# Shifted attention: one split of q and k for all heads, spread by transfers, a second GpSimd addition in each second unit, and sequences that follow each other without a drain

## The edit

The setup block ends with the logarithms of the shift weights; the bias table is made in the main block, between the preparation of the first sequence and its first scores. q and k of all heads come from one projection to 128 partitions, are split once, stored to DRAM and read back by twelve transfers into the two stacks. In each second unit GpSimd also adds its two sums, and TensorE transposes the result with four transposes instead of eight matmuls. The hardware loop is gone: the units of all sequences are numbered through, and the transposition and projection of a sequence's context stand at steps 6 and 7 of the next sequence.

```diff
+def adds_both(g):
+    return g % 2 == 0
...
+        parts = sb("parts", [P, NPARTS, T], BF16)
+        psum_all = [sb(f"psum_all{k}", [P, T]) for k in R]
+        parts_dram = nc.dram_tensor("at0_parts_dram", (P, NPARTS, T), BF16, kind="Internal").ap()
...
             @block.sync
+                def distribute(k):
+                    sp.wait_ge(S["parts_made"], k + 1)
+                    if k >= 1:
+                        sp.wait_ge(S["stacks_in"], STACKS * k)
+                    sp.dma_start(parts_dram, parts[:, :, :]).then_inc(S["parts_stored"], 16)
+                    sp.wait_ge(S["parts_stored"], 16 * (k + 1))
+                    for first, kinds, stack in ((0, QPARTS, qS[k % 2][:, :, :]), (D, KPARTS, kS[k % 2][:, :, PAD0:])):
+                        for n, part in enumerate(kinds):
+                            src = parts_dram[first:first + D, part, :].rearrange("(h d) t -> d h t", d=DH0)
+                            sp.dma_start(stack[n * DH0:(n + 1) * DH0, :, :], src).then_inc(S["stacks_in"], 16)
+                load(0)
+                load(1)
+                distribute(0)
+                for i in range(B + 1):
+                    if i + 1 < B:
+                        distribute(i + 1)
+                    if i >= 1:
+                        sp.wait_ge(S["y_ready"], i)
+                        sp.dma_start(h_out[(i - 1) * T:i * T, :].rearrange("(t p) d -> p t d", p=P), y[(i - 1) % 2][:, :, :]).then_inc(stored[(i - 1) % 2], 16)
+                    if i + 2 < B:
+                        load(i + 2)
...
             @block.vector
+                def rests(k):
+                    dve.wait_ge(S["high_ready"], k + 1)
+                    dve.tensor_tensor(rest[:, :], ps_T[:, :], parts[:, HIGH, :], ALU.subtract).then_inc(S["T_used"], 1)
+                def lowers(k):
+                    dve.wait_ge(S["middle_ready"], k + 1)
+                    dve.tensor_tensor(parts[:, LOWER, :], rest[:, :], parts[:, MIDDLE, :], ALU.subtract).then_inc(S["parts_made"], 1)
...
+                moment(0)
+                normalised(0)
+                keep(0)
+                rests(0)
                 for h in range(HEADS0):
                     s.did(dve.scalar_tensor_tensor(alibi[h % 2][:, :], dist[:, :], slope[:, h:h + 1], mask[:, :], ALU.mult, ALU.add))
+                    if h == 0:
+                        lowers(0)
                     s.wait()
                     for j in range(NSH):
                         s.did(dve.tensor_scalar(bias[:, h, j, :], alibi[h % 2][:, :], log_pi[:, h, j:j + 1], None, ALU.add))
...
+                for i in range(B + 1):
+                    for step in range(UNITS if i < B else 8):
+                        g = UNITS * i + step
+                        if i < B:
+                            maxima(g)
+                        if i + 1 < B:
+                            if step == 5:
+                                rests(i + 1)
+                            if step == 7:
+                                lowers(i + 1)
...
+                        if 5 <= g < UNITS * B + 5:
+                            normalise(g - 5)
+                        if 2 <= g < UNITS * B + 2:
+                            inverse(g - 2)
...
             @block.gpsimd
-                        pool.tensor_tensor(psum_p[u % 3][:, :, :], prob[u % 2][:, 0:2, :], prob[u % 2][:, 2:4, :], ALU.add).then_inc(S["summed"], 1)
+                for g in range(B * UNITS):
+                    i, u = divmod(g, UNITS)
+                    pool.wait_ge(S["probs_ready"], g + 1)
+                    if g >= 3:
+                        pool.wait_ge(S["pT_ps"], g - 2)
+                    pool.tensor_tensor(psum_p[g % 3][:, :, :], prob[g % 2][:, 0:2, :], prob[g % 2][:, 2:4, :], ALU.add).then_inc(S["added"], 1)
+                    if adds_both(g):
+                        pool.wait_ge(S["added"], g + 1)
+                        pool.tensor_tensor(psum_all[g // 2 % 2][:, :], psum_p[g % 3][:, 0, :], psum_p[g % 3][:, 1, :], ALU.add).then_inc(S["summed"], 1)
+                    if i + 1 < B and 8 <= u < 11:
+                        summed_values(i + 1, u - 8)
...
             @block.tensor
+                def both_parts(k):
+                    pe.wait_ge(S["T_used"], USE0["parts", k] + 1)
+                    pe.matmul(ps_T[:, :], wqk[:, :], xnT[:, :], start=True, stop=True).then_inc(S["T_ps"], 1)
...
+                def transposes(g):
+                    if g >= 1:
+                        pe.wait_ge(S["pT_ready"], g)
+                    if adds_both(g):
+                        pe.wait_ge(S["summed"], g // 2 + 1)
                         for t in range(TT):
+                            mm = pe.transpose(ps_pT[:, t * P:(t + 1) * P], psum_all[g // 2 % 2][:, t * P:(t + 1) * P], ident[:, :])
                     else:
+                        pe.wait_ge(S["added"], g + 1)
                         for t in range(TT):
                             for j in range(NSH // 2):
+                                mm = pe.matmul(ps_pT[:, t * P:(t + 1) * P], psum_p[g % 3][:, j, t * P:(t + 1) * P], ident[:, :],
                                                start=(j == 0), stop=(j == NSH // 2 - 1))
+                    mm.then_inc(S["pT_ps"], 1)
```

More of the change, by code:

```diff
@@ L543, with bank_uses @@
 STACK = len(QPARTS) * DH0
+def bank_uses():
+    order = [(n, 0) for n in ("rows", "parts", "value", "sum")]
+    for i in range(B + 1):
+        for name, k in (("rows", i + 1), ("parts", i + 1), ("context", i - 1), ("out", i - 1), ("value", i + 1), ("sum", i + 1)):
+            if 0 <= k < B:
+                order.append((name, k))
+    return {one: n for n, one in enumerate(order)}
+USE0 = bank_uses()
+def adds_both(g):
+    return g % 2 == 0
 def shifted_attention(nc, w, h_in, h_out):
@@ L559, in sem @@
             return sems[-1]
+        R = range(2)
         wq_once, wk_once = (sb(f"w{n}_once", [D + 1, D]) for n in "qk")
[L563 to L567, removed]
+        wqk = sb("wqk", [D + 1, 2 * D])
         wv = sb("wv", [D + 1, D])
@@ L579, in shifted_attention @@
         mask = sb("mask", [P, FB])
-        alibi = [sb(f"alibi{k}", [P, FB]) for k in range(2)]
+        alibi = [sb(f"alibi{k}", [P, FB]) for k in R]
         bias = sb("bias", [P, HEADS0, NSH, FB])
@@ L589, in shifted_attention @@
         xnT = sb("xnT", [D + 1, T])
[L591 to L595, removed]
+        parts = sb("parts", [P, NPARTS, T], BF16)
+        rest = sb("rest", [P, T])
@@ L596, in shifted_attention @@
+        qS = [sb(f"qS{b}", [STACK, HEADS0, T], BF16) for b in R]
+        kS = [sb(f"kS{b}", [STACK, HEADS0, PAD0 + T], BF16) for b in R]
         vT = sb("vT", [D, PAD0 + T])
[L597 to L600, removed]
+        vsumT = [sb(f"vsumT{k}", [D, T]) for k in R]
+        vsum = [sb(f"vsum{b}", [P, TT, D]) for b in R]
@@ L611, in shifted_attention @@
+        y = [sb(f"y{b}", [P, TT, D]) for b in R]
+        ps_att = [ps(f"ps_att{s}", [P, 2, T]) for s in R]
         ps_T = ps("ps_T", [P, T])
         ps_pT = ps("ps_pT", [P, T])
[L613 to L619, removed]
+        ps_c = [ps(f"ps_c{k}", [P, T]) for k in R]
@@ L712, in _ @@
                 s.wait()
[L716 to L737, removed]
@@ new lines, in _ @@
+                for i in range(B + 1):
+                    for step in range(UNITS if i < B else 8):
[7 more added lines that the diff above has]
+                                lowers(i + 1)
+                        if i >= 1 and step == 6:
+                            dve.wait_ge(S["T_ps"], USE0["context", i - 1] + 1)
+                            dve.tensor_copy(contextT[0:D, :], ps_T[0:D, :]).then_inc(S["T_used"], 1)
+                        if i >= 1 and step == 7:
+                            residual(i - 1)
+                        if 5 <= g < UNITS * B + 5:
+                            normalise(g - 5)
+                        if 2 <= g < UNITS * B + 2:
+                            inverse(g - 2)
+                        if i + 1 < B:
+                            if step == 0:
+                                moment(i + 1)
+                            if step == 1:
+                                normalised(i + 1)
+                            if step == 8:
+                                keep(i + 1)
@@ L923, in _, with rows, highs @@
-                sequences(act, prepare, body)
+                def rows(k):
+                    act.wait_ge(S["T_ps"], USE0["rows", k] + 1)
+                    act.activation(xnT[0:D, :], ps_T[0:D, :], ACT.Copy).then_inc(S["T_used"], 1)
+                def highs(k):
+                    act.wait_ge(S["T_ps"], USE0["parts", k] + 1)
+                    if k >= 1:
+                        act.wait_ge(S["parts_stored"], 16 * k)
+                    act.activation(parts[:, HIGH, :], ps_T[:, :], ACT.Copy).then_inc(S["high_ready"], 1)
@@ new lines, in middles, with value, value_sum @@
+                def middles(k):
+                    act.wait_ge(S["T_used"], USE0["parts", k] + 2)
```

(169 more changed lines are left out.)

290 lines of the change are left out of this document (72 added, 218 removed).

## What the kernel has to compute

```python
def _L0_attn_ref(x, Wq, bq, Wk, bk, Wv, bv, Wo, bo, shift_logits, alibi_slope):
    H, DH, SHIFTS, WINDOW = 4, 16, (0, 4, 8, 12), 64
    q, k0, v0 = split(x @ Wq.T + bq), split(x @ Wk.T + bk), split(x @ Wv.T + bv)
    K = jnp.stack([shift_time(k0, s) for s in SHIFTS], axis=2)
    V = jnp.stack([shift_time(v0, s) for s in SHIFTS], axis=2)
    att = jnp.einsum('bhtd,bhskd->bhstk', q / math.sqrt(DH), K)
    att = att + mask[None, None, None] + alibi[None, :, None]
    att = att + jnp.log(softmax(shift_logits) + 1e-08)[None, :, :, None, None]
    att = jax.scipy.special.logsumexp(att, axis=2)
    p = jax.nn.softmax(att, axis=-1)
    ctx = jnp.einsum('bhtk,bhskd->bhtd', p, V)
    return ctx.transpose(0, 2, 1, 3).reshape(Bt, Tt, H * DH) @ Wo.T + bo
```

## The kernel as it stood

| | |
|---|---|
| Time, median of three runs | 7028.69 us |
| The profiled execution's own time | 7026.45 us |
| Its span | 7024.4 us |
| Busy, share of the span | PE 53%, VectorE (DVE) 46%, ScalarE (ACT) 35%, GpSimd (POOL) 63% |
| First instruction of the attention | 445.35 us after the start of the span |
| First exponential of the first sequence | 513.53 us |
| Last addition to the attention's output | 1142.1 us |
| Additions of the shifts, L952 (GpSimd) | x128, 301.8 us busy, 2358 ns each |
| Bias and maximum, L816 (VectorE) | x256, 303.2 us busy, 1221 ns each |
| Exponentials, L903 (ScalarE) | x128, 255.5 us busy, 1996 ns each |
| Adding and transposing, L1007 (PE) | x2048, 263.4 us busy, 284 ns each |

### Profiler output for the unedited kernel

One profiled execution on the slowest core, in us unless ns is written; L12 is line 12 of the kernel. 1 busy time (PEld: TensorE's weight loads), 2 busy tenths in 40 slices (PEclk: granted clock), 3 DMA queues, 4 the chain that ended last, 5 costly groups with the idle time before them and its releaser, 6 DMA issues.

```text
span 7024.4 us, 53311 instructions
## 1 busy us (share of the span) xinstructions
PE 3736.3 (53%) x12042; PEld 2037.5 (29%) x12042; DVE 3202.4 (46%) x12134; ACT 2449.7 (35%) x6539; POOL 4445.7 (63%) x4418
## 2 busy tenths in 40 slices
PE   3549997973333445445454454444544545543348
PEld 1216775431111222222222222222222222221226
DVE  4557775438543344344444444444444444443101
ACT  1226664322332333333333333333333333332222
POOL 3305552004777777777777777777777777777770
PEclk8558887655666666666766766667667666666665
DMA  1000000221111222222222222221222222222220
GB/s 23 16 4 4 4 4 21 82 84 51 51 52 52 71 52 53 70 55 53 52 72 52 52 52 72 53 52 52 72 53 52 72 52 52 53 53 52 53 53 8
DMA packets 202986, 339.55 MB, mean 48 GB/s; under 512 B 117359, under 2 KB 117940, under 8 KB 202688
## 3 DMA queue, kind: packets, MB, share of 16 engines
q0 software_dynamic: 135168, 272.90, 15.2%
q1 hardware_dynamic: 67520, 63.39, 2.8%
HBM read 305.60 MB, written 30.43 MB: 48 GB/s over the span
## 4 chain that ended last, share of the span: by engine, by line
POOL 56%; issue 18%; PE 2%; DVE 1%; ACT 0%; DMA 0%; POOLq 0%; SPq 0%; DVEq 0%; ACTq 0%
POOL sq_rows L1712 56%; PE sq_ps_o L1770 0%; PE sq_ps_c L1752 0%; PE sq_ps_c L1754 0%; PE sq_ps_d L1741 0%; PE sq_ps_t L1761 0%; PE sq_ps_c L1753 0%; DMA sq_d_x<-h 0%; PE sq_ps_o L1783 0%; DVE sq_d_negmax L1940 0%; DVE sq_is_cand L2029 0%; DVE sq_row_f L2031 0%; DVE sq_is_cand L2027 0%; PE sq_ps_v L1794 0%; PE sq_ps_t L1779 0%
## 5 line engine op out<-in xcount | busy, mean ns | idle before, releaser
L1712 POOL DMA_INDIRECT sq_rows<-in_L_ffn_table,sq_row x4096 | 3968.4, 969 | 1376.1 <-issue 1248.0
L1794 PE MATMUL sq_ps_v<-sq_rows,sq_ident 128*128 128x512 f32 x2048 | 1490.1, 895 | 2533.4 <-ACT sq_rows L1925 2523.5
L1925 ACT ACTIVATE sq_rows<-sq_rows,sq_weight 128x128 f32<-128x128 f32 x4096 | 1223.2, 387 | 2859.6 <-DMA sq_rows<-in_L_ffn_table,sq_row 2859.3
L1794 PEld LDWEIGHTS sq_ps_v<-sq_rows,sq_ident 128*128 128x128 f32 x2048 | 579.0, 298 | 3321.5 <-issue 3305.0
L2072 DVE TENSOR_REDUCE sq_kv<-sq_ps_v 128x128 f32<-128x512 f32 x256 | 176.8, 690 | 2684.7 <-PE sq_ps_v L1794 2684.7
L952 POOL TENSOR_TENSOR at_psum_p<-at_prob 128x1024 f32<-128x1024 f32 x128 | 301.8, 2358 | 316.1 <-ACT at_prob L903 312.6
L1741 PE MATMUL sq_ps_d<-sq_d_q,sq_d_k 64*128 64x512 f32 x512 | 337.2, 784 | 123.9 <-DMA sq_d_x<-h 63.6
L816 DVE CUSTOM_DVE_ANT_1 at_att<-at_ps_att,at_bias 128x1024 f32<-128x1024 f32 x256 | 303.2, 1221 | 70.9 <-PE at_ps_att L995 42.8
L903 ACT ACTIVATE at_prob<-at_att,at_negmax 128x2048 f32<-128x2048 f32 x128 | 255.5, 1996 | 72.8 <-DVE at_negmax L819 72.8
L1007 PEld LDWEIGHTS at_ps_pT<-at_ident,at_psum_p 128*128 128x128 f32 x2048 | 256.2, 199 | 40.4 <-issue 34.8
L1007 PE MATMUL at_ps_pT<-at_ident,at_psum_p 128*128 128x128 f32 x2048 | 263.4, 284 | 0.0
(11 more groups left out here) (347 smaller groups left out, 5797.4 us busy)
## 6 DMA issues: line engine op xcount, KB each, us to landing
sq_rows<-in_L_ffn_table,sq_row POOLq DMA_INDIRECT x4096
qkvT<-exp_rows SPq DMA_DIRECT2D x32, 768.0 KB, 3.3
sq_d_q<-qkvT SPq DMA_DIRECT2D x8, 1024.0 KB, 5.7
sq_d_k<-qkvT SPq DMA_DIRECT2D x8, 1024.0 KB, 9.7
sq_d_v<-qkvT SPq DMA_DIRECT2D x8, 1024.0 KB, 12.2
tok_rows<-in_L_tok_hash_rows,tok_idx_now POOLq DMA_INDIRECT x128, 2.4
tok_chars<-in_x SPq DMA_DIRECT2D x8, 128.0 KB
h<-tok_h_tok SPq DMA_DIRECT2D x8, 128.0 KB, 2.0
```

The costliest lines, as they stand in the source:

```text
L1712: pool.indirect_dma_start(rows[r.at(UN, j) % GSLOTS][:, k, :], None, w2["table"], bass.IndirectOffsetOnAxis(row[(4 * r.c + t) % 3][:, h, k ...
L1794: mm = pe.matmul(ps_v[:, :], ident[:, :], slot[:, 4 * g:4 * g + 4, :].rearrange("p k c -> p (k c)"), start=(g == 0), stop=(g == TOPK // 4 ...
L1925: ins = act.activation(slot[:, k, :], slot[:, k, :], ACT.Copy, scale=weight[(4 * r.c + t) % 3][:, h, k:k + 1])
```

## On the chip

Change in run time: -1.8%.

The kernel takes 6900.53 us (median of 8 runs, 6895.06 to 6912.90) against 7027.92 us before (8 runs, 7026.60 to 7033.03): a ratio of 0.9821, with a 95% interval of 0.981 to 0.9831. It is 127 us faster, or 1.8%, and 62 us short of the 190 that were forecast; 6900.53 is over 15 us above the upper end of the forecast range. With a line of 2% between faster and same it counts as the same, to which the prediction gave 0.02. The profiled execution took 6899.1 us.

What follows compares the result with a forecast made beforehand. GpSimd was taken as the limit, 3.1 us a unit and 57 us a sequence instead of 80. From 7028.7 us, 160 for the sequences and 30 for the earlier start were subtracted, giving 6838 us, range 6800 to 6885.

Steps and rivals of the forecast that it cites:

- The start: Before the first sequence: bias tables made during its preparation and eight projections become one; first exponential some 30 us earlier.
- The undisturbed unit: Inside a sequence: GpSimd becomes the limit at 3.1 us a unit on average, TensorE's pace before being 3.46.
- The drains: Between sequences everything drained, 17.3 us from last exponential to next first; part of 80 us a sequence becoming 57.
- The step that failed: Units preparing the next sequence: some microseconds for table loads and waits, within 57 us a sequence instead of 80.
- The way to the other side: Attention: TensorE's clock falls waiting for GpSimd, units take 5 us, stacks stall, about 7045 us; same 0.02, slower 0.02.
- GpSimd's second addition: Each second unit: one 128x512 addition on GpSimd, taken as 1.2 us; TensorE falls to about 2.8 us a unit.
- The last drain: After the eighth sequence: one remaining drain of about 12 us, within 468 us instead of 629.
- The transfers of the stacks: Transfers of the stacks while a sequence runs: they have half a sequence to land.

## Afterwards

### Why the prediction was right on the gain and wrong on its size

The main cause, outright: the kernel became 127 us faster because the gaps between sequences, in which the units of one sequence were finished before the next began, fell from 127 to 19 us in sum (that order put back alone costs 56 us), and the first sequence starts 28 us earlier. The rest of the forecast was to come from shorter units inside the seven sequences that prepare a next one, and there nothing was gained: from first to last exponential pass 63.4 us on average, 62.6 before, where the forecast of 57 us a sequence, less a boundary of 2.8, leaves about 54. Those 60 us were lost because TensorE, which runs its instructions in the order written, waited in each of these sequences for operations that were not ready (up to 5.2 us at a time), and ran at its lower clock after such waits. With the transposes of the value sums three steps later, and the value projection and GpSimd's value sums one step later, and nothing taken out, the kernel took 6842.9 us (four executions, 6831.0 to 6877.5); the forecast was 6838.

- **The start: right.** Making the bias table while the first sequence is prepared, and one projection instead of eight, was put at 30 us; the first exponential came 513.5 - 485.7 = 27.8 us earlier. The two were not tried apart.
- **The undisturbed unit: right.** GpSimd was forecast as the limit at 3.1 us a unit; pairs of units in the last sequence, which prepares nothing, take 6.20 us. The second addition was put at 1.2 us and takes 1.32 on average.
- **The drains: right.** They were to go, and a boundary takes 2.8 us instead of 17 to 20. With all units of a sequence finished before the next begins, and the context's transposition and projection left in the next sequence, the kernel took 6956.6 us, 56 more, with 11.8 us a boundary. The remaining 6 to 8 us of each boundary went with that transposition and projection, as the rows suggest; they were not put back alone.
- **The step that failed:** "some microseconds for table loads and waits in the preparing units", 57 us a sequence. The 57 are 50 us of GpSimd's additions in 16 units and 4.5 us of value sums, which leaves 2.5 us for that term; the seven sequences took 66.1 us on average, so it was 11.6, and 7 x 9.1 = 64 us are the whole shortfall of 62. I counted each engine's work and took it that waits would be filled. But the value sums of the next sequence stand at step 12 in TensorE's order, and GpSimd, which now has the second additions to do as well, makes them late: 32.0 us of waiting in seven waits, up to 5.2 us each, and the gap between two exponentials is 10.3 us in most sequences instead of 3.1. At step 8 the value projection waits up to 1.4 us (8.2 us in six waits) for VectorE's residual addition, and the gap is 7.2 us in most. A wait costs more than its length: at step 12 the 5.1 us of waiting are followed by matmuls that are 1.7 us slow, and at step 8 the 1.4 us by matmuls that are 1.8 us slow.
- **The way to the other side came in part.** The rival of the forecast was a clock that falls when TensorE waits for GpSimd, units of 5 us, and 7045 us in the end. After the 5.1 us wait, 16 matmuls took 3.67 us, against 1.95 at the full clock. With the transposes of the value sums alone moved later the wait was gone, but the kernel took 6883.1 us, 17 us less than the changed kernel where 34 or more were expected, and a new slow stretch had a granted clock of 0.80. With the same order and three times the transposes in each second unit, needless work of some 0.9 us in 64 units, it took 6855.7 us and that stretch stood at 1.00. So work that is thrown away made the kernel 27 us faster, and the clock rose with it. The Trainium skill, "TensorE: Matmul & The Clock Gate", section "HAM oscillation — how this bites in real kernels", tells of this: idle gaps between bursts of matmuls put the array back to the lower clock, so that the next burst starts slow. The trace agrees, 3.67 against 1.95 us after the wait.
- **GpSimd's second addition: a loss as it was built.** The forecast counted on it to bring TensorE from 3.46 to about 2.8 us a unit. Undone alone, the kernel took 6867.3 us, 33 us less than with it: TensorE then sets the pace at 3.46 us a unit, its clock is 1.00 (0.86 with the addition, same stretch), and its wait for the value sums falls from 32.0 to 9.1 us. With the value sums and the value projection moved later the addition is at best a small gain: 6842.9 us with it (6831.0 to 6877.5), 6852.5 without (6850.3 to 6857.0), where 0.36 us in 128 units would be 46.
- **The last drain** was put at 12 us and takes 1012.7 - 996.1 = 16.6 us, at a granted clock of 0.62; before the change it took 13.2 us at 0.96.
- **The transfers of the stacks: right.** They were given half a sequence to land, and TensorE's list of waits has none for a stack.

How much of the 62 us is waiting and how much is clock in the changed kernel itself isn't separated: each run that took away a wait moved the clock too. Nor was the wait at step 8 tried alone: the gap there fell to 5.0 us with the value projection a step later, but also to 5.2 us with the needless transposes and the projection left where it was. What the single split of q and k is worth was not tried alone either.

### What to carry to other kernels

When the work of the pacing engine is made shorter, look at what stands next in the order of every engine that runs in order, above all one-off work for the next stage, and ask whether its input is made by the engine that is now the last; place such work where its input has long been done. Add up the busy times for the lower bound only: here the bound of the undisturbed units held to 0.1 us, and some 60 of the 527 us from the first exponential to the end were lost, most of it around two waits a sequence. Work taken from TensorE was worth little here when what was left no longer kept its clock up; compare matmuls of one shape before and after each wait (3.67 against 1.95 us here) before counting on it.

### What the runs showed of the hardware that was not expected

VectorE's subtraction that makes the low part (two inputs in SBUF, L768) takes 0.68 us while GpSimd is idle and 1.74 us while GpSimd adds (2.29 in one of the seven preparing sequences); the bias table's four operations (L816) take 2.48 us alone and 4.05 us when GpSimd's value sums begin beside them, at 468.48. The timeline of VectorE in the changed kernel, in the start and in a preparing unit:

```profile
466.72 0.68 DVE L768 TENSOR_TENSOR at_parts<-at_rest,at_parts 128x512 bf16<-128x512 f32 x1
467.33 4.05 DVE L816 TENSOR_SCALAR at_bias<-at_alibi,at_log_pi 128x896 f32<-128x896 f32 x4
...
473.48 2.48 DVE L816 TENSOR_SCALAR at_bias<-at_alibi,at_log_pi 128x896 f32<-128x896 f32 x4
...
574.31 1.74 DVE L768 TENSOR_TENSOR at_parts<-at_rest,at_parts 128x512 bf16<-128x512 f32 x1
```

The 1.74 us stand just ahead of the residual addition for which TensorE waits at step 8. The Trainium skill, "SBUF — State Buffer", section "Who interferes with whom", says that a VectorE instruction with two SBUF inputs contends with a GpSimd instruction that reads SBUF; 0.68 against 1.74 us agrees. L816 reads a single table, so what slows it stays open. The main operation of VectorE here, which reads PSUM and the bias, stayed at 1.22 us beside GpSimd.
